# Attention on one Trainium2 core: causal masks written ahead of the products for row maxima, another queue for the maxima's transfers, and paired sums over values

**Trace summary.** How to read it: one execution, slowest core, us unless ns; L and a number is a source line. 1 busy time by engine, 2 the same in 40 slices (tenths; PEclk the granted TensorE clock), 3 DMA queues, 4 the chain that set the end, 5 groups by cost and what they waited for, 6 DMA issues and landing times. The chain is left out here.

```text
span 2136.5 us, 40732 instructions
## 1 busy us (share of the span) xinstructions
PE 1635.5 (77%) x15078; PEld 940.0 (44%) x15078; DVE 1547.8 (72%) x5324; ACT 966.7 (45%) x1687; POOL 471.6 (22%) x877
## 2 busy tenths in 40 slices
PE   4524999999994228239999999975488889889898
PEld 3301333333331114113333333332377788788898
DVE  1633777777764959437777777718998998998961
ACT  0501666666673004106666766662423532531440
POOL 0600222332234776202222222231000000000000
PEclk9855999999997558559999999995656756757675
DMA  5321111111100002210111111000000000000000
GB/s 121 135 78 36 33 40 43 46 40 40 37 2 1 0 20 76 88 44 25 46 41 40 41 41 47 2 1 1 1 2 6 7 2 7 7 2 7 7 7 6
DMA packets 52370, 65.49 MB, mean 31 GB/s; under 512 B 10045, under 2 KB 32390, under 8 KB 51598
## 3 DMA queue, kind: packets, MB, share of 16 engines
q1 hardware_dynamic: 50110, 59.18, 8.7%
q10 hardware_dynamic: 2064, 3.74, 0.7%
HBM read 47.40 MB, written 14.70 MB: 29 GB/s over the span
## 5 line engine op out<-in xcount | busy, mean ns | idle before, releaser
L915 ACT ACTIVATE probs<-psum 128x512 f32<-128x512 f32 x1152 | 622.8, 596 | 464.3 <-PE psum L1000 460.1
L854 DVE TENSOR_REDUCE neg_two<-psum 128x2 f32<-128x1024 f32 (+3 forms) x480 | 495.7, 1078 | 189.7 <-PE psum L960 153.4
L809 POOL TENSOR_SCALAR_AFFINE_SELECT probs<-probs 128x256 f32<-128x256 f32 (+1 forms) x640 | 230.8, 361 | 805.2 <-ACT probs L915 789.1
L1000 PE MATMUL psum<-qop,kop 112*128 112x512 bf16 (+7 forms) x1536 | 354.0, 333 | 54.7 <-DMA qop<-max_t 49.0
L1781 PE MATMUL psum<-x_wts,x_hot_a 128*64 128x16 f16 x4096 | 339.5, 315 | 19.1 <-DVE x_gel L1656 10.7
L1781 PEld LDWEIGHTS psum<-x_wts,x_hot_a 128*64 128x64 f16 x4096 | 339.4, 271 | 22.0 <-issue 16.3
L947 PE MATMUL psum<-kop,qop 48*128 48x512 bf16 (+3 forms) x1536 | 227.2, 349 | 152.5 <-DVE neg_two L854 55.5
L1021 PE MATMUL psum<-probs,vop 128*32 128x512 f32 (+3 forms) x3072 | 309.8, 498 | 4.0 <-ACT out_sb L922 2.7
L854 DVE TENSOR_REDUCE neg_max<-psum 128x2 f32<-128x768 f32 (+3 forms) x224 | 194.3, 916 | 106.3 <-PE psum L960 106.2
L1000 PEld LDWEIGHTS psum<-qop,kop 112*128 112x128 bf16 (+1 forms) x1536 | 109.1, 98 | 267.1 <-ACT probs L915 169.6
L947 PEld LDWEIGHTS psum<-kop,qop 48*128 48x128 bf16 x1536 | 60.9, 95 | 322.8 <-issue 123.3
(11 more groups left out here) (220 smaller groups left out, 1783.2 us busy)
## 6 DMA issues: line engine op xcount, KB each, us to landing
qop<-q_parts SPq DMA_DIRECT2D x192, 48.0 KB
kop<-k_parts SPq DMA_DIRECT2D x192, 48.0 KB
q_parts<-parts SPq DMA_DIRECT2D x16, 384.0 KB, 2.6
k_parts<-parts SPq DMA_DIRECT2D x16, 384.0 KB, 2.6
qop<-q_parts SPq DMA_DIRECT2D x192, 32.0 KB
kop<-k_parts SPq DMA_DIRECT2D x192, 32.0 KB
qop<-q_parts SPq DMA_DIRECT2D x192, 16.0 KB
kop<-k_parts SPq DMA_DIRECT2D x192, 16.0 KB
```

Of the source, the lines that this page charges most:

```text
L809: nc.gpsimd.affine_select(out=blocks, in_=blocks, compare_op=ALU.is_ge, fill=0.0, base=0, pattern=[[0, blocks.shape[1]], [1, P]], channel_ ...
L854: ins = nc.vector.tensor_reduce(dst, ring_pair(job)[:, :, at:at + len(pairs) * w] .rearrange("p b (i k) -> p b i k", k=w), AX.X, ALU.max, ...
L915: nc.scalar.activation(probs[:, n % PBUF, :], score[n % SCORES], ACT.Exp, scale=float(DH) ** -0.5).then_inc(exped, 1)
L1000: last = nc.tensor.matmul(score[n % SCORES][:, at:at + wide], kop[quad % NG][rows, place(h), key * P:(key + 1) * P], qop[quad % NG][rows, ...
```

**Old kernel.**

| what | measured |
|---|---|
| median of 3 runs | 2138.31 us |
| the profiled execution, its own time / its span | 2138.26 / 2136.5 us |
| TensorE matmul (PE) busy, whole span | 1635.5 us (77%) |
| VectorE (DVE) busy | 1547.8 us (72%) |
| ScalarE (ACT) busy | 966.7 us (45%) |
| 267 to 480 us, steady attention (213 us): PE / DVE / ACT busy | 197.86 / 167.02 / 148.09 us |
| the same stretch: granted TensorE clock | 1.00 of full |

**Computes.**

```python
scores = jnp.einsum('bhqd,bhkd->bhqk', q, k)
causal = jnp.triu(jnp.ones((T, T), dtype=bool), k=1)
scores = jnp.where(causal, -jnp.inf, scores)
weights = jax.nn.softmax(scores / jnp.sqrt(jnp.float32(dh)), axis=-1)
out = jnp.einsum('bhqk,bhkd->bhqd', weights, v)
```

**Change tried.** Three things are edited. (1) `form_two` now first waits for a free bank pair and writes the masks of each job (opening the accumulation), for both jobs, and then forms both; each job is released to VectorE by its own last product, where before the last mask released. (2) `store_max` moves from SyncE to ScalarE: for the first quad ahead of the first exponential, then at slot 29 of 36 of the quad before. SyncE keeps the operand loads alone. (3) `weigh` no longer runs every cycle: in cycles 0, 2, 5 and 7 of a quad two units are summed one after the other, in cycle 3 one, and in cycles 1, 4, 6 and 8 none. The number of matmuls, reductions and transfers stays the same.

```diff
--- before.py
+++ after.py
@@ -666,7 +666,9 @@
 LEAD = NU + 4
 TURN_CYCLE = 6
 OUT_CYCLE = 2
+SUM_BLOCKS = {0: (2, 1), 2: (2, 1), 3: (1,), 5: (2, 1), 7: (2, 1)}
 COPY_SLOT = (QH * 4 + 1, QH + 1)
+STORE_SLOT = QH * (TURN_CYCLE + 1) + 1
 
 
 def forms_before(cycle):
@@ -777,23 +779,10 @@
         with nc.Block() as block:
             @block.sync
             def _(sp):
-                def store_max(quad):
-                    sp.wait_ge(ring_read, turn_job(quad) + 1)
-                    for parity in range(2):
-                        dst = qop[quad % NG][max_rows(parity), parity * (QH // 2):(parity + 1) * (QH // 2), :]
-                        half = MAXROWS // 2
-                        sp.dma_start(dst.rearrange("a i (t q) -> a (i t) q", q=P),
-                                     max_t[parity * half:(parity + 1) * half, :]).then_inc(max_in, 16)
-
-                for quad in range(1, NG):
+                for quad in range(1, QUADS):
+                    if quad >= NG:
+                        sp.wait_ge(scored, NU * QH * (quad - NG + 1))
                     load_operands(sp, k, quad // NG, quad % NG)
-                store_max(0)
-                for quad in range(QUADS):
-                    if quad >= 1 and quad + NG - 1 < QUADS:
-                        sp.wait_ge(scored, NU * QH * quad)
-                        load_operands(sp, k, (quad + NG - 1) // NG, (quad + NG - 1) % NG)
-                    if quad + 1 < QUADS:
-                        store_max(quad + 1)
 
             @block.gpsimd
             def _(pool):
@@ -922,9 +911,20 @@
                     nc.scalar.activation(out_sb[:, half * CH:(half + 1) * CH], out_ps[half],
                                          ACT.Copy).then_inc(out_ready, 1)
 
+                def store_max(quad):
+                    act.wait_ge(ring_read, turn_job(quad) + 1)
+                    for parity in range(2):
+                        dst = qop[quad % NG][max_rows(parity), parity * (QH // 2):(parity + 1) * (QH // 2), :]
+                        half = MAXROWS // 2
+                        act.dma_start(dst.rearrange("a i (t q) -> a (i t) q", q=P),
+                                      max_t[parity * half:(parity + 1) * half, :]).then_inc(max_in, 16)
+
+                store_max(0)
                 for quad in range(QUADS):
                     for slot in range(NU * QH):
                         exp(NU * QH * quad + slot)
+                        if slot == STORE_SLOT and quad + 1 < QUADS:
+                            store_max(quad + 1)
                         if slot == COPY_SLOT[1] and quad:
                             copy_out(quad - 1, 1)
                         if slot == COPY_SLOT[0]:
@@ -933,13 +933,26 @@
 
             @block.tensor
             def _(pe):
-                def form(quad, i):
+                def free(quad, i):
+                    job = form_job(quad, i)
+                    if job >= 2:
+                        pe.wait_ge(ring_read, job - 1)
+
+                def mask(quad, i):
+                    job = form_job(quad, i)
+                    first = True
+                    for pairs, t, k0, w, at in pieces(i):
+                        for n in range(len(pairs) if k0 <= t * P < k0 + w else 0):
+                            x = at + n * w + t * P - k0
+                            for parity in range(2):
+                                nc.tensor.matmul(ring(job, parity)[:, x:x + P], k.ident16[:, :], k.mask_a[:, :],
+                                                 start=first, stop=False, skip_group_check=True)
+                            first = False
+                    return not first
+
+                def form(quad, i, masked):
                     job = form_job(quad, i)
                     q, key = qop[quad % NG], kop[quad % NG]
-                    if i == 0:
-                        pe.wait_ge(loaded[quad % NG], LOADS * (quad // NG + 1))
-                    if job >= 2:
-                        pe.wait_ge(ring_read, job - 1)
                     for pairs, t, k0, w, at in pieces(i):
                         for n, p in enumerate(pairs):
                             for parity in range(2):
@@ -947,29 +960,19 @@
                                 last = nc.tensor.matmul(ring(job, parity)[:, at + n * w:at + (n + 1) * w],
                                                         q[product_rows(h), place(h), t * P:(t + 1) * P],
                                                         key[product_rows(h), place(h), k0:k0 + w],
-                                                        start=(at + n == 0), stop=True, skip_group_check=True)
-                    return last
-
-                def mask(quad, i):
-                    job = form_job(quad, i)
-                    last = None
-                    for pairs, t, k0, w, at in pieces(i):
-                        for n in range(len(pairs) if k0 <= t * P < k0 + w else 0):
-                            for parity in range(2):
-                                x = at + n * w + t * P - k0
-                                last = nc.tensor.matmul(ring(job, parity)[:, x:x + P], k.ident16[:, :], k.mask_a[:, :],
-                                                        start=False, stop=True, skip_group_check=True)
-                    return last
+                                                        start=(at + n == 0 and not masked), stop=True,
+                                                        skip_group_check=True)
+                    last.then_inc(ring_full, 1)
 
                 def form_two(quad, i):
-                    form(quad, i)
-                    formed = form(quad, i + 1)
-                    first, second = mask(quad, i), mask(quad, i + 1)
-                    if first and second:
-                        first.then_inc(ring_full, 1)
-                        second.then_inc(ring_full, 1)
-                    else:
-                        (first or second or formed).then_inc(ring_full, 2)
+                    if i == 0:
+                        pe.wait_ge(loaded[quad % NG], LOADS * (quad // NG + 1))
+                    free(quad, i)
+                    first = mask(quad, i)
+                    free(quad, i + 1)
+                    second = mask(quad, i + 1)
+                    form(quad, i, first)
+                    form(quad, i + 1, second)
 
                 def turn_max(quad):
                     job = turn_job(quad)
@@ -1037,8 +1040,10 @@
                     for s in range(2 if cycle >= 0 else 0):
                         scores(QH * cycle + 2 + s)
                     if cycle >= 1:
-                        weigh(cycle - 1)
-                weigh(CYCLES - 1)
+                        for back in SUM_BLOCKS.get(c, ()):
+                            weigh(cycle - back)
+                for back in SUM_BLOCKS[0]:
+                    weigh(CYCLES - back)
                 turn_out(QUADS - 1)
 
 
```

**Outcome.** Slower: a run takes 0.86% more time than it did.

The changed kernel takes 2155.31 us, median of 4 runs (2153.43 to 2156.07), against 2137.25 us before, 4 runs: a ratio of 1.0086, 95% interval 1.0068 to 1.0104. It is 18 us slower.

A forecast was written before the change was run, and what follows sets the result against it. It took steady cycles with two sums to be bound by TensorE and those with none by VectorE. The terms summed as 2138 - 51 + 56 + 8 - 5 = 2146 us, range 2098 to 2182.

The forecast's parts named there:

- the wait that goes: Start of each layer's attention: TensorE's idle time for the maxima's transfer, 49.0 us in all, nearly all goes, about -49 us.
- the quads that grow: Steady quads of nine cycles: estimated +2 us each, +56 us for some 28 quads with forms ahead.
- the clock inside the attention: Clock during the steady quads: the prediction had no term for it.
- the masks of the lead-in: Lead-in of the attention: masks written ahead take off 5 us.
- the clock at a layer's start: After the wait at the start of attention: some -2 us for the slow clock.
- Uneven cycles cost: Steady cycles: two sums take 3.7 us, bound by TensorE; none takes 3.0, bound by VectorE; a pair 6.7 against 6.48.
- The rival: Steady quads: TensorE's unevenness is absorbed, quads cost about the same, about 2095 us; no own chance, faster overall 0.35.
- The last cycles without forms add 8: Last cycles, where no forms are made: they may add 8 us.
- the cycles save 0.2 where masks go ahead: Steady cycles without sums: masks ahead save 0.2 us, no more, as the second job's bank is awaited before the first form.

**Why the direction was right and the size was not.**

The forecast was 8 us slower; 18 us were measured. Its two large terms, the wait that goes and the quads that grow, were right in their mechanism and to some 5 us in size. The step that failed is among the small terms: the clock inside the attention was put at nothing and cost 6.3 us, the masks of the lead-in were booked at -5 us and gave 1.3, and the clock at a layer's start was booked at -2 us and came out at +1.

The main cause of the slower time is the pairing of the sums over values. With everything else of the change in place and one unit summed in every cycle, the kernel took 2093.1 us; with the pairs 2155.3, 62 us more. Moving the transfers of the maxima alone gave 2091.2 us, 46 us under the 2137.5 before. The masks ahead, added to that, are the 2 us between 2091.2 and 2093.1. So -46, +2 and +62 make the 18 us.

Point by point:

- *The wait at each layer's start goes, -49 us.* Right. TensorE had waited 49.0 us, half of it in each layer, because SyncE issued the store behind the loads of three quads; with the store issued from ScalarE at 164.67 us nothing waits for it, and the first scores start at 173.0 instead of 197.3 us. With the store alone moved, the way from a layer's first reduction to its first score product fell by 49.5 us over both layers. The Trainium skill, "DMA: Bandwidth & Descriptors", section "Issuing engines are not separate DMA queues", says that issuing from several engines only saves the issuing sequencer's time. The traces agree: it was SyncE's issue time, 0.28 to 0.72 us a transfer in the stretch ahead of the store, that the store stood behind; issued from ScalarE it delayed nobody.

- *Uneven cycles cost: 3.7 us with two sums, 3.0 with none, where two cycles took 6.48; +2 us a quad.* Right, and in these two cycles nearly to the digit: 3.71 and 2.91 us in the trace. A quad of nine cycles grew by 1.82 us, from 29.69 to 31.51. That this came so near to 2 is partly luck: the two cycles make only 0.14 us of it, and the rest, in the other seven, was put in by estimate ("more where there are few masks or a long sum") and not worked out. The rival, by which both engines absorb the unevenness and the time is 2095 us, is out: the quads did not stay at 29.7 us. That VectorE's reductions are what makes it cost was shown by halving the columns that they read: pairs then took 28.70 us a quad and singles 28.25, a difference of 0.45 us where it is 1.71 at full length (one run each). The mechanism: the ring between the two engines holds two jobs, so neither can run ahead by more than that; this is read from the code and the waits, and a deeper ring was not run. A cycle with two sums leaves VectorE idle for 1.3 us, and that work can't be made up in the next, where TensorE waits 0.68 us for VectorE and 0.25 us for ScalarE. What the pairs save is smaller: two sums of 1.00 us each from start to start take 1.86 us together, 0.56 us less over a quad.

- *The last cycles without forms add 8.* The number came out, in part by luck: the last two quads of each layer (in the first, 614.0 to 663.9 us before) grew by 2.9 and 1.5 us, 8.9 in all. But a fall of the clock for 3.4 us, which the prediction didn't have, lies in each layer's last quad but one. With the pairs alone a fall of that length cost a quad 1.64 us (33.42 against 31.78), so by estimate some 3.3 of the 8.9 us are the clock's. Another 0.9 came with the store's move alone (27.30 and 26.99 us where the last quad but one took 26.68).

- *The lead-in's masks take off 5, and the cycles save 0.2 where masks go ahead.* Wrong. With the sums left even, masks ahead made the quad 29.80 us instead of 29.68. Where the first job of a cycle carries the masks, VectorE's idle time falls from 0.81 to 0.49 us; where only the second does, they still wait for VectorE and now hold up the first form too, 0.89 us where it was 0.82. The prediction named the wait for both banks and still booked the gain. In the lead-in the masks ahead gave 0.6 us a layer, from 42.05 us with the store alone moved to 41.42, not 2.5.

- *The clock after the wait gives back 2.* Wrong: without the wait, the first layer's first quad still ran partly at the lower of the two levels, 1.2 GHz, until 187.3 us, 14.3 us after the first scores; in the second layer it was 14.3 us again. Before, with the wait, it was 8.5 and 14.6 us. Against the repeating quad the first quads lost 4.3 us after and 3.2 before, so about 1 us came on instead of 2 going off.

- *What the sum lacked: the clock inside the attention.* It was put at nothing, and this is the largest part of the miss. Before, the granted clock was full from 206 to 670 us. With the change it falls to 1.2 GHz twice in each layer: for 6.8 us in the tenth quad, which takes 34.7 instead of 31.5 us, 6.3 us in both layers, and for 3.4 us in the last quad but one, which is counted above. In the repeating quads it fell only where pairs and reductions of full length came together: with single sums it held, and with pairs and the halved reductions it held too. With the pairs alone, masks and store as before, it fell again and again for 3.4 us, in eight of the first layer's thirteen repeating quads, and the kernel took 2229.3 us. Ahead of a fall TensorE had no wait longer than 1.00 us, and single sums without a fall had one of 1.00 us in each quad too; but it waited more in all: from 267 to 480 us it was busy 180.8 of 213 us after, 184.4 with the pairs alone, 194.8 with single sums, 195.5 with pairs and halved reductions and 197.9 before. The Trainium skill, "TensorE: Matmul & The Clock Gate", section "A second HAM failure mode: psum-queue depth-cycling", tells of another kernel, whose clock changes back and forth because TensorE is often idle for short times between groups of matmuls. The traces agree as to what happens, falls of 3.4 and 6.8 us with waits of 1.00 us at most; what decides when one comes was not tried and stays open.

The account: -50.7 for the lead-ins (the wait and the masks there), +51.0 for the first fourteen quads of each layer at 1.82, +6.3 for the clock's longer falls, +8.9 for the last two quads, +1.1 more for the first quads, in all +16.6 of the 16.9 us between the spans of the two traces (2136.5 and 2153.4). The forecast had it at +8: the clock's longer falls (6.3), the masks in the lead-in (about 3.7) and the clock in the first quad (about 3) were missed, and 5 too much was booked for the quads.

**What to carry to other kernels.**

Where two engines in order hand work to each other through a ring of two, count the cycle on both for each kind of cycle, not their mean: work gathered into every second cycle lets one engine starve in it and the other wait in the next, and here the 0.14 us that a pair of sums saved didn't pay for that. Before moving small transfers, look at what their queue's engine issues ahead of them: here one store behind the loads of three quads was worth 46 us, and the same change without the pairs was 2% faster than the kernel before (2093.1 us). An operation moved ahead of a wait gains only if its own wait ends earlier; here half of the masks waited for the same bank as before.

**What the runs showed of the hardware that was not expected.**

- The granted clock fell from 2.4 to 1.2 GHz in the middle of steady work although no wait of TensorE ahead of the fall was longer than 1.00 us: with the whole change (TensorE busy 180.8 of 213 us) for 6.8 us and, near the end, for 3.4 us in each layer, at the same two places of both, and many times for 3.4 us with the pairs alone (184.4 of 213). With single sums (194.8), with the store alone moved (198.3), and with pairs and halved reductions (195.5) it held for all of the repeating quads. What decides it is not shown.
- In the fall of 6.8 us a pair of sums, 24 matmuls, took 4.47 us instead of 2.35, nearly twice as long, while the whole quad lost only 3.17 us.
- With the store alone moved, ScalarE's issue of a transfer took 0.72 us in the median (1.60 the longest), two a quad, between exponentials of 0.6 us, and the quad did not grow: 29.68 against 29.69 us.
